# Another fixed order of the steps in a decoder layer on one core

## The chip, the cores and the metric

The kernel runs on one core of a Trainium2 chip. The metric is device time in microseconds. The program has one launch, and its time is that of the one core. An execution took 318.66 us as the median of three (317.96 to 319.34).

The engines are named as in the profile: PE is TensorE's matmul queue, PEld its weight loads, DVE is VectorE, ACT is ScalarE, POOL is GpSimd and SP is SyncE, which here only starts transfers.

## The reference

Input `x` is 8 batches of 128 tokens with 128 features, in float32; `ctx` has the same shape. A layer norm follows each of three parts, and each adds its input back:

```
x = layernorm(x + attn(x))           # depthwise conv (7 taps) -> sigmoid * tanh -> decay scan
                                     #   -> out_w -> + residual -> RMS norm
x = layernorm(x + xattn(x, ctx))     # 16 heads of 8 features, causal softmax, Wq Wk Wv Wp
x = layernorm(x + ffn(x))            # three routed linears (gate, up, down), top 2 of 8 experts,
                                     #   inner width 512; silu(gate) * up, then down
```

Every expert is computed for every token and weighted by the router's coefficients, zero for all but two.

## The kernel before

A tile is one batch: 128 tokens by 128 features. There are 8 tiles. All products of the experts are made in three matmuls on pairs of high and low halves: each float32 operand is split into a part that fits TensorE's faster float32 form and the rest.

The program has no dynamic scheduling. `schedule()` builds one list of steps, `plan`, and each engine walks it from start to end and issues its own part of each step. So the list sets the order of the work on every engine, and an engine that waits in one step holds back every later step of its own. Waits are on semaphores, and the order does not change what waits for what, with one exception: `job_before` (line 420) takes the buffers of the scores in PSUM in turn, by the order of the jobs `K`, `Q`, `S` and `ST` in the list. From the eighth job on they all use one pair of banks, so each such job waits until the one before it has been read.

The steps are short names:

- `GC`, `C1`: the depthwise convolution on PE, 7 taps for one half of the batches (4 tiles) in `GC`; each `C1` is one tap of the gate or of the candidate (`C1` 0 to 6, 7 to 13) of the second half. The candidate of the first half is computed on DVE (line 993). `DC` makes the diagonal matrices of the last seven taps on ACT; it waits for `C1` 6.
- `GT` h: tanh on ACT, then on DVE the gating (line 1022) and four decay scans (line 1024). `O` h: the product with `out_w` (line 779), the residual on DVE (line 1038) and the squares on ACT (line 634). `N1`, `N1A`, `N1B`: the two norms, with the inverse roots on POOL (lines 492 and 493) and the scaling on DVE (line 1047, four instructions, and line 1069, four). `X1`: the transposes of the result.
- `W` c: one of 12 pieces of the experts' weights, 512 KB each. SP loads it into one of three slots, ACT casts it to its high half (line 590), and POOL (line 507), or DVE for c = 2, 5, 7, 8 and 11 (line 981), makes the low half. The slot is then free, and SP loads piece c + 3 into it (line 454).
- `K`, `KE`, `Q`, `QE` u: the keys and queries of two tiles on PE (lines 717 and 719), then the split into halves, ACT (line 582) and DVE (line 965). `Q` may start once `KE` of the same pair is through on DVE, as both use one pair of banks.
- For each tile t: `V` values, `VM` its masked form on POOL, `S` t p the scores of half the heads, with DVE's maximum (line 1075), `NM` the maxima's halves, `A` their transposes into the queries (line 1094 on DVE), `ST` t p the scores again, transposed, with exp on ACT (line 645) and the causal select on POOL (line 540), `PV` t p the product with the values, and with it DVE's reciprocal (line 1099) after p = 1, `WO` the output product, `N2` its norm, `X2` the transpose, `LG` the routers' logits and the top 2 on DVE.
- For each tile t of the experts: `XE` k scales the tile's tokens by four experts' coefficients on POOL (line 557), `T` k transposes them (line 869), ACT and DVE make the halves (lines 662 and 1156). `G` t e and `U` t e are three matmuls each (line 893). After the last `G` and `U`, ACT and DVE make the inner activations (lines 668, 1162, 1170), `IT` transposes them (line 903), `L` and `LL` are the router of the down product, `D` t half c its three matmuls each (line 941), and `F` the last norm and the result.

The list has two parts. `EARLY` (line 59) is written out by hand: the first layer part for the first half of the tiles, the weights, tile 0 of the attention, and the start of tile 1. After it the list follows the experts' order (`expert_plan`, line 89), counted in units of one `G`, `U` or `D`, 24 in a tile. The steps of the attention of the next tiles are put in at their due positions: `TILE_AT` (line 63) holds, for 16 steps of a tile, a position between 0 and 24, `PAIR_AT` (line 64) the same for `K`, `KE`, `Q`, `QE`. `SPAN` (line 65) maps the positions of tiles 1 and 2 to other stretches, and `BRANCH_AT` (line 66) holds absolute positions for the second half of the first layer part (`GT`, `O`, `N1`, `N1A`, `N1B`, `X1`). Steps with a position at or before the count are put ahead of the next unit.

Of the kernel before, what the change touches and what calls it, by code (L numbers as in the profile page):

```python
# [55 lines left out]

EARLY = [('WM', 9), ('GC',), ('AX',), ('GT', 0), ('W', 0), ('W', 1), ('O', 0), ('RD',), ('N1', 0), ('C1',), ('C1',), ('C1',), ('K', 0), ('C1',), ('C1',), ('W', 2), ('C1',), ('C1',), ('N1A', 0), ('N1B', 0), ('W', 3), ('DC',), ('KE', 0), ('V', 0), ('C1',), ('C1',), ('X1', 0), ('C1',), ('Q', 0), ('VM', 0), ('W', 4), ('QE', 0), ('W', 5), ('C1',), ('S', 0, 0), ('S', 0, 1), ('W', 6), ('C1',), ('NM', 0), ('V', 1), ('W', 7), ('A', 0), ('W', 8), ('ST', 0, 0), ('ST', 0, 1), ('C1',), ('VM', 1), ('PV', 0, 0), ('W', 9), ('PV', 0, 1), ('WO', 0), ('W', 11), ('N2', 0), ('X2', 0), ('W', 10), ('LG', 0), ('S', 1, 0), ('XE', 0), ('XE', 1), ('C1',), ('T', 0), ('S', 1, 1), ('T', 1), ('XE', 2), ('XE', 3), ('NM', 1), ('V', 2), ('A', 1)]

TILE_AT = [1.0, 6, 3, 4.5, 7.5, 10, 11, 12.5, 12.5, 14, 15, 16.5, 17.5, 20.0, 18.0, 20.5]
PAIR_AT = [6.5, 6.5, 8.5, 9.5]
SPAN = {1: (-2.0, 10.0), 2: (8.0, 25.0)}
BRANCH_AT = [-3.5, 7.6, 9.0, 12.0, 16.0, 17.9]


def before_tiles():

    taps = iter(range(2 * TAPS))
    for step in EARLY:
        yield step if step != ("C1",) else ("C1", next(taps))


def tile_plan(t):


    nxt = t + 1
    steps = [("A", t), ("VM", nxt), ("ST", t, 0), ("ST", t, 1), ("PV", t, 0), ("PV", t, 1), ("S", nxt, 0), ("WO", t),  # L80
             ("S", nxt, 1), ("N2", t), ("NM", nxt), ("X2", t), ("LG", t), ("V", t + 2), ("XE", 4 * t),
             ("XE", 4 * t + 1)]
    steps = [(at, step) for at, step in zip(TILE_AT, steps) if step[0] == "XE" or step[1] < B]
    if t % TP == TP - 1 and nxt < B:
        steps += list(zip(PAIR_AT, [("K", nxt // TP), ("KE", nxt // TP), ("Q", nxt // TP), ("QE", nxt // TP)]))
    return steps
# [42 lines left out]
def schedule():  # L129
# [24 lines left out]
    for t in range(1, B):  # L154

        start, end = SPAN.get(t, (per_tile * (t - 2), per_tile * (t - 1)))
        attention += [(start + (end - start) * at / per_tile, step) for at, step in tile_plan(t)]

    attention += list(zip(BRANCH_AT, [("GT", 1), ("O", 1), ("N1", 1), ("N1A", 1), ("N1B", 1), ("X1", 1)]))
    attention.sort(key=lambda x: x[0])  # L160
# [1138 lines left out]
```

## Time and profile before

| | value |
|---|---|
| median of 3 executions | 318.66 us |
| the profiled execution: its time | 319.34 us |
| its span in the profile | 317.6 us |
| mean granted clock of TensorE over the span | 0.923 |
| PE, DVE, ACT, POOL busy | 284.1, 198.8, 85.8, 106.1 us |

Time outside the span is 1.74 us in the profiled execution. A granted clock of 1.00 is TensorE's upper level of 2.4 GHz, 0.50 is 1.2 GHz. Busy time of PE includes matmuls at either level, so a busy PE is not a fast one. The chain of the work that ended last is, by the profile's own count, 74% PE, 16% DVE, 3% without anything to wait for, 2% each POOL and ACT.

The stretches differ. Up to about 66 us the first layer part, tile 0 of the attention and the weights run; PE has long waits there. From about 76 us the experts of tile 0 run beside the attention of tiles 1 and 2. From about 115 us to about 310 us PE has no wait that lasts.

### The profile page before, as it was taken

The page shows a single profiled execution, that of the slowest core. Times are in us where ns is not written, and L with a number is a line of the kernel's source. Part 1 is how long each engine was busy: PE and PEld are TensorE (multiplying, and loading weights), DVE is VectorE, ACT ScalarE, POOL GpSimd, SP SyncE. Part 2 cuts the span into 40 slices and gives each one's busy share as a digit, 9 for nine tenths or more (in the row PEclk, how much of TensorE's full clock was granted, in tenths as well). Part 3 has the DMA queues.
Part 4 walks back from the last instruction along what each step waited for, and adds up shares of the span by engine and source line. Part 5 has one row for each costly group of instructions (what it writes and reads, how often), then busy time and mean ns, then how long its engine had stood idle before and what let it go on. Part 6 is the DMA issues. An engine that isn't in the chain of part 4 may idle for free.

```text
span 317.6 us, 4970 instructions
## 1 busy us (share of the span) xinstructions
PE 284.1 (89%) x1899; PEld 206.0 (65%) x1899; DVE 198.8 (63%) x550; ACT 85.8 (27%) x150; POOL 106.1 (33%) x120
## 2 busy tenths in 40 slices
PE   6549978477987989999999999999999999999992
PEld 2235544244765758787876777777778778788771
DVE  4985573664157667548774963696568748653374
ACT  3603646113221612421141115211411312221010
POOL 4562755542202740640334036003602420410001
PEclk9958976655699999999999999999999999999999
DMA  7932254000000000000000000000000000000000
GB/s 220 343 106 83 75 178 155 0 2 0 1 2 0 3 0 3 0 2 0 2 8 2 1 10 0 0 2 8 3 0 2 8 2 0 11 1 10 0 0 17
DMA packets 5553, 10.03 MB, mean 32 GB/s; under 512 B 917, under 2 KB 3349, under 8 KB 5525
## 3 DMA queue, kind: packets, MB, share of 16 engines
q1 hardware_dynamic: 4666, 8.77, 8.4%
q10 hardware_dynamic: 864, 0.94, 0.9%
q8 instruction: 15, 0.25, 0.3%
q14 instruction: 8, 0.07, 0.1%
HBM read 9.19 MB, written 0.52 MB: 31 GB/s over the span
## 4 chain that ended last, share of the span: by engine, by line
PE 74%; DVE 16%; issue 3%; POOL 2%; ACT 2%; DMA 1%; POOLq 0%; SPq 0%; DVEq 0%
PE PS L893 26%; PE PS L941 13%; PE PS L717 5%; PE PS L869 5%; PE PS L710 4%; PE PS L825 3%; PE PS L802 3%; PE PS L836 3%; PE PS L797 2%; DVE CAND L1024 2%; PE PS L839 2%; PE PS L814 2%; DVE ROOM L1205 2%; PE PS L916 2%; DMA XT<-x_t 1%
## 5 line engine op out<-in xcount | busy, mean ns | idle before, releaser
L893 PE MATMUL PS<-WH,XH 128*128 128x512 f32 x128 | 57.7, 451 | 0.0
L557 POOL TENSOR_TENSOR ROOM<-X,CGU 128x512 f32<-128x512 f32 x32 | 33.2, 1040 | 58.7 <-DVE CGU L1149 38.5
L893 PE MATMUL PS<-WH,XL 128*128 128x512 f32 x128 | 51.2, 400 | 0.0
L893 PE MATMUL PS<-WL,XH 128*128 128x512 f32 x128 | 51.1, 399 | 0.0
L1156 DVE TENSOR_TENSOR XL<-PS,XH 128x512 fp32r<-128x512 f32 x32 | 22.0, 687 | 30.6 <-ACT XH L662 30.4
L662 ACT CAST XH<-PS 128x512 fp32r<-128x512 f32 x32 | 18.8, 586 | 58.7 <-PE PS L869 58.7
L893 PEld LDWEIGHTS PS<-WH,XL 128*128 128x128 f32 x128 | 24.4, 190 | 5.8
L893 PEld LDWEIGHTS PS<-WH,XH 128*128 128x128 f32 x128 | 24.3, 190 | 5.0 <-issue 0.6
L893 PEld LDWEIGHTS PS<-WL,XH 128*128 128x128 f32 x128 | 24.7, 193 | 2.4
L492 POOL TENSOR_SCALAR ZR<-ZMV 128x1 f32<-128x1 f32 x8 | 2.4, 300 | 70.3 <-DVE ZMV L1111 70.3
L540 POOL TENSOR_SCALAR_AFFINE_SELECT PT<-PT 128x1024 f32<-128x1024 f32 x16 | 18.1, 1134 | 22.3 <-ACT PT L645 22.3
L710 PE MATMUL PS<-XT,DIAG 128*128 128x512 f32 x42 | 24.9, 726 | 0.3 <-ACT DIAG L605 0.3
L941 PE MATMUL PS<-WH,ITH 128*128 128x512 f32 x56 | 25.1, 448 | 0.0
L869 PE MATMUL PS<-ID,ROOM 128*128 128x128 f32 x128 | 20.7, 287 | 2.2 <-POOL ROOM L557 1.8
L1205 DVE SCALAR_TENSOR_TENSOR ROOM<-PS,CD,ROOM 128x128 f32<-128x128 f32 x56 | 19.6, 351 | 4.1 <-PE PS L941 2.3
L941 PE MATMUL PS<-WH,ITL 128*128 128x512 f32 x56 | 22.2, 396 | 0.0
L869 PEld LDWEIGHTS PS<-ID,ROOM 128*128 128x128 f32 x128 | 16.7, 148 | 8.5 <-POOL ROOM L557 3.4
L941 PE MATMUL PS<-WL,ITH 128*128 128x512 f32 x56 | 22.1, 395 | 0.0
L1075 DVE TENSOR_REDUCE NM<-PS 128x8 f32<-128x1024 f32 x16 | 19.4, 1212 | 3.1 <-PE PS L802 3.0
L645 ACT ACTIVATE PT<-PS 128x1024 f32<-128x1024 f32 x16 | 16.3, 1025 | 12.8 <-PE PS L825 12.8
L507 POOL TENSOR_TENSOR WL<-ROOM,WH 128x1024 fp32r<-128x1024 f32 x7 | 16.9, 2418 | 3.4 <-ACT WH L590 3.4
L719 PE MATMUL PS<-AUX 128*128 128x256 f32 x32 | 15.9, 496 | 0.0
(165 smaller groups left out, 512.7 us busy)
## 6 DMA issues: line engine op xcount, KB each, us to landing
ROOM<-w_gate SPq DMA_DIRECT2D x4, 512.0 KB, 8.4
ROOM<-w_up SPq DMA_DIRECT2D x4, 512.0 KB, 4.0
ROOM<-w_down SPq DMA_DIRECT2D x4, 512.0 KB, 4.6
RO<-rows SPq DMA_DIRECT2D x1, 516.0 KB, 7.8
X<-x_tok ACTq DMA_DIRECT2D x1, 512.0 KB, 3.9
XT<-x_t SPq DMA_DIRECT2D x2, 256.0 KB, 6.2
CT<-ctx_t SPq DMA_DIRECT2D x1, 512.0 KB, 5.8
y_out<-ROOM SPq DMA_DIRECT2D x8, 64.0 KB, 1.5
```

The lines of the kernel that those rows point to most:

```text
L507: g.tensor_tensor(WL[:, w, o:o + WCH], RAW[:, c % WBUF, :], WH[:, w, o:o + WCH].bitcast(F32), ALU.subtract).then_inc(w_lo[c % WBUF], 1)
L540: g.affine_select(out=v, in_=v, compare_op=ALU.is_ge, fill=0.0, base=0, pattern=[[0, 2 * NG], [1, P]], channel_multiplier=-1).then_inc(p_s ...
L557: g.tensor_tensor(XE[:, k % 2, :, :], X[:, t, None, :].broadcast_to([P, 4, P]), CGU[:, t, r, 4 * q:4 * q + 4, None].broadcast_to([P, 4, P] ...
L645: s.activation(PT[:, 2 * p:2 * p + 2, :, :].rearrange("k s g q -> k (s g q)"), PS[:, b:b + 2, :].rearrange("k s c -> k (s c)"), ACT.Exp).t ...
L662: s.copy(XH[:, r, q * 512:q * 512 + 512], PS[:, turn_bank(k), :]).then_inc(f_h, 1)
L710: return mm(PS[:, bank, :].rearrange("p (b t) -> p b t", b=HB), DIAG[:, k, :], XT[:, HB * h:HB * h + HB, k:k + P], start=k == 0, stop=k == ...
L869: last = transpose(PS[:, turn_bank(k), e * P:(e + 1) * P], XE[:, k % 2, e, :], ID[:, :])
L893: last = mm(PS[:, product_bank(t, r), :], a[:, r, cut], w[:, r, e * I:(e + 1) * I], start=e == 0 and n == 0, stop=e == E - 1 and n == 2)
L941: last = mm(PS[:, down_bank(t, half), :], a[:, cut], w[:, 2, o:o + 512], start=c == 0 and n == 0, stop=c == IC - 1 and n == 2)
L1075: v.tensor_reduce(NM[:, 2 * p:2 * p + 2, :], PS[:, b:b + 2, :] .rearrange("q s (g k) -> q s g k", g=NG), AX_X, ALU.max, negate=True)\
L1156: v.tensor_tensor(XL[:, r, c], PS[:, turn_bank(k), :], XH[:, r, c].bitcast(F32), ALU.subtract)\
L1205: ins = v.scalar_tensor_tensor(YD[:, e % 2, :], PS[:, down_bank(t, half), j * P:(j + 1) * P], CD[:, e:e + 1], src, ALU.mult, ALU.add)
```

## The change

Only the five tables change. No instruction is added or removed, and the text below the tables stays as it is.

```diff
-EARLY = [('WM', 9), ('GC',), ('AX',), ('GT', 0), ('W', 0), ('W', 1), ('O', 0), ('RD',), ('N1', 0), ('C1',), ('C1',), ('C1',), ('K', 0), ('C1',), ('C1',), ('W', 2), ('C1',), ('C1',), ('N1A', 0), ('N1B', 0), ('W', 3), ('DC',), ('KE', 0), ('V', 0), ('C1',), ('C1',), ('X1', 0), ('C1',), ('Q', 0), ('VM', 0), ('W', 4), ('QE', 0), ('W', 5), ('C1',), ('S', 0, 0), ('S', 0, 1), ('W', 6), ('C1',), ('NM', 0), ('V', 1), ('W', 7), ('A', 0), ('W', 8), ('ST', 0, 0), ('ST', 0, 1), ('C1',), ('VM', 1), ('PV', 0, 0), ('W', 9), ('PV', 0, 1), ('WO', 0), ('W', 11), ('N2', 0), ('X2', 0), ('W', 10), ('LG', 0), ('S', 1, 0), ('XE', 0), ('XE', 1), ('C1',), ('T', 0), ('S', 1, 1), ('T', 1), ('XE', 2), ('XE', 3), ('NM', 1), ('V', 2), ('A', 1)]
-TILE_AT = [1.0, 6, 3, 4.5, 7.5, 10, 11, 12.5, 12.5, 14, 15, 16.5, 17.5, 20.0, 18.0, 20.5]
-PAIR_AT = [6.5, 6.5, 8.5, 9.5]
-SPAN = {1: (-2.0, 10.0), 2: (8.0, 25.0)}
-BRANCH_AT = [-3.5, 7.6, 9.0, 12.0, 16.0, 17.9]
+EARLY = [('WM', 9), ('GC',), ('AX',), ('GT', 0), ('W', 0), ('O', 0), ('RD',), ('N1', 0), ('W', 1), ('C1',), ('C1',), ('C1',), ('C1',), ('C1',), ('C1',), ('C1',), ('K', 0), ('N1A', 0), ('W', 2), ('N1B', 0), ('W', 3), ('DC',), ('KE', 0), ('C1',), ('C1',), ('X1', 0), ('C1',), ('V', 0), ('Q', 0), ('QE', 0), ('VM', 0), ('W', 4), ('W', 5), ('C1',), ('S', 0, 0), ('S', 0, 1), ('W', 6), ('NM', 0), ('C1',), ('V', 1), ('A', 0), ('W', 7), ('W', 8), ('C1',), ('ST', 0, 0), ('ST', 0, 1), ('VM', 1), ('PV', 0, 0), ('W', 9), ('PV', 0, 1), ('WO', 0), ('W', 11), ('N2', 0), ('W', 10), ('X2', 0), ('LG', 0), ('S', 1, 0), ('XE', 0), ('XE', 1), ('C1',), ('T', 0), ('S', 1, 1), ('T', 1), ('XE', 2), ('XE', 3), ('NM', 1), ('V', 2), ('A', 1)]
+TILE_AT = [2.0, 4, 4, 5.5, 10.0, 10, 11, 11.5, 12.5, 14, 15, 16.5, 17.5, 19.5, 20.0, 20.5]
+PAIR_AT = [6.5, 7, 7.5, 8]
+SPAN = {1: (-1.5, 10.0), 2: (7, 24)}
+BRANCH_AT = [0, 7.6, 10.5, 12, 18, 19.9]
```

What the tables give, as excerpts of the list before (B) and after (A), worked out from the functions above. First the stretch from the last `A` of `EARLY` to the end of tile 0 of the experts:

```
B  A1 GT1 ST1,0 G0,0 ST1,1 VM2 G0,1 T2 K1 KE1 PV1,0 G0,2 Q1 QE1 PV1,1 G0,3 T3 S2,0 G0,4 WO1 S2,1
A  A1 GT1 G0,0 VM2 ST1,0 G0,1 T2 ST1,1 K1 KE1 G0,2 Q1 QE1 G0,3 T3 PV1,0 PV1,1 S2,0 G0,4 WO1 S2,1
B  U0,0 XE5 A2 N11 U0,1 U0,2 T4 XE6 ST2,0 U0,3 ST2,1 N1A1 U0,4 VM3 U0,5 T5 XE7 PV2,0 U0,6 U0,7 IT0
     PV2,1 S3,0 N1B1
A  U0,0 XE4 XE5 A2 U0,1 VM3 ST2,0 U0,2 T4 XE6 N11 ST2,1 U0,3 N1A1 U0,4 U0,5 T5 XE7 U0,6 PV2,0 PV2,1
     S3,0 U0,7 IT0 WO2 S3,1
```

Then a later tile with keys and queries (the pair 2; pair 3 has the same order):

```
B  U1,0 A3 U1,1 LL0 U1,2 T8 XE10 ST3,0 U1,3 U1,4 ST3,1 U1,5 T9 XE11 VM4 U1,6 K2 KE2 U1,7 PV3,0
     D0,0,0 T10 Q2 D0,0,1 QE2 PV3,1 D0,0,2 S4,0
A  U1,0 U1,1 LL0 A3 U1,2 T8 XE10 U1,3 VM4 ST3,0 U1,4 U1,5 T9 XE11 ST3,1 U1,6 K2 KE2 U1,7 Q2 QE2
     D0,0,0 T10 D0,0,1 PV3,0 PV3,1 D0,0,2 S4,0
```

The tiles between have the same moves without `K`, `KE`, `Q`, `QE`.

## Rows read from the trace of the kernel before

**Rows 1.** The page's part on transfers: count, KB each, us from issue to landing.
```profile
ROOM<-w_down SPq DMA_DIRECT2D x4, 512.0 KB, 4.6
```
**Rows 2.** Busy us (instructions) by stretch: PE, PEld, DVE, ACT, POOL; clock, DMA, GB/s.
```profile
40.00:50.00 10.00, 7.14 (x45) 4.31 (x44) 8.46 (x10) 4.26 (x5) 3.83 (x2) 0.68 0.57 184
...
60.00:70.00 10.00, 7.68 (x29) 3.96 (x29) 6.06 (x20) 2.00 (x4) 5.42 (x4) 0.50 0.01 2
...
80.00:90.00 10.00, 9.28 (x65) 7.41 (x63) 1.92 (x2) 1.74 (x3) 2.32 (x2) 0.77 0.00 1
...
190.00:210.00 20.00, 20.00 (x174) 15.26 (x173) 11.51 (x23) 6.75 (x9) 5.48 (x5) 1.00 0.00 1
```
**Rows 3.** Instructions in time (start, us, engine): scans, and what ran beside and behind.
```profile
21.47 1.22 PE L779 MATMUL PS<-OW,CAND 128*128 128x128 f32 x4 [1.62 <-DVE CAND L1024]
...
14.12 7.61 DVE L1024 TENSOR_TENSOR_SCAN CAND<-DEC,GATE 128x128 f32<-128x128 f32 x4
...
75.81 1.37 DVE L1024 TENSOR_TENSOR_SCAN CAND<-DEC,GATE 128x128 f32<-128x128 f32 x4
...
16.26 4.87 POOL L507 TENSOR_TENSOR WL<-ROOM,WH 128x1024 fp32r<-128x1024 f32 x2
```
**Rows 4.** The same view: step N1's scaling for both halves, and XE on POOL.
```profile
26.66 1.14 DVE L1047 SCALAR_TENSOR_TENSOR Y<-Y,RS,RO 128x128 f32<-128x128 f32 x4 [2.93 <-POOL RS L493]
...
106.45 2.66 DVE L1047 SCALAR_TENSOR_TENSOR Y<-Y,RS,RO 128x128 f32<-128x128 f32 x4 [1.54 <-POOL RS L493]
...
106.30 1.04 POOL L557 TENSOR_TENSOR ROOM<-X,CGU 128x512 f32<-128x512 f32 x1
```
**Rows 5.** The same view: step N1B's scaling and the low half of piece 3.
```profile
32.35 3.06 DVE L1069 TENSOR_SCALAR Y<-Y,MV,RSTD 128x128 f32<-128x128 f32 x4 [1.49 <-POOL RSTD L493]
...
32.20 2.35 POOL L507 TENSOR_TENSOR WL<-ROOM,WH 128x1024 fp32r<-128x1024 f32 x1
```
**Rows 6.** The same view: after the queries of pair 0.
```profile
41.47 1.22 DVE L981 TENSOR_TENSOR WL<-ROOM,WH 128x1024 fp32r<-128x1024 f32 x1
42.84 2.50 DVE L1075 TENSOR_REDUCE NM<-PS 128x8 f32<-128x1024 f32 x2 [0.16 <-PE PS L802]
...
39.18 1.11 ACT L582 ACTIVATE LOW<-PS,CO 128x1024 fp32r<-128x1024 f32 x1 [1.68 <-PE PS L719]
```
**Rows 7.** The same view: routers' step of tile 0 and the low half of piece 10.
```profile
62.08 2.20 DVE L1130 TENSOR_TENSOR DV<-V 128x2 f32<-128x2 f32 x1
...
61.92 2.34 POOL L507 TENSOR_TENSOR WL<-ROOM,WH 128x1024 fp32r<-128x1024 f32 x1 [2.31 <-ACT WH L590]
```
**Rows 8.** The same view: pair 1's queries, then pair 2's path from keys to queries.
```profile
87.83 0.67 PE L717 MATMUL PS<-X1T,WQ 128*128 128x256 f32 x2 [0.72 <-DVE KS L965]
...
140.12 0.60 PE L717 MATMUL PS<-X1T,WQ 128*128 128x256 f32 x2
...
138.49 1.23 DVE L965 TENSOR_TENSOR KS<-PS,LOW 128x1024 fp32r<-128x1024 f32 x1 [2.80 <-ACT LOW L582]
...
137.27 1.11 ACT L582 ACTIVATE LOW<-PS,CO 128x1024 fp32r<-128x1024 f32 x1 [2.31 <-PE PS L719]
```
**Rows 9.** The chain that ended last (start, us): 18 matmuls, six units.
```profile
294.55 4.41 PE PS L893 x18
```
**Rows 10.** Instructions in time: end of tile 0 of the experts.
```profile
114.00 0.66 PE L903 MATMUL PS<-ID,ROOM 128*128 128x128 f32 x4 [0.86 <-DVE ROOM L1170]
...
113.25 0.69 DVE L1170 SCALAR_TENSOR_TENSOR ROOM<-ROOM,PS 128x512 f32<-128x512 f32 x1 [1.05 <-PE PS L893]
...
106.66 1.03 ACT L645 ACTIVATE PT<-PS 128x1024 f32<-128x1024 f32 x1
```
**Rows 11.** The same view: LL of tile 1, its last DVE instruction, QSA's length.
```profile
161.10 0.22 PE L922 MATMUL PS<-ID,LT 8*128 8x8 f32 x1
...
160.50 0.69 DVE L1094 TENSOR_TENSOR QSA<-PS,QS 128x512 fp32r<-128x512 f32 x1
...
164.04 0.17 DVE L1195 TENSOR_TENSOR CD<-DC 128x8 f32<-128x8 f32 x1
```

## The prediction

> **What bounds the kernel now.** I read the stretches first: in each, the reader is to compare PE's busy time with the stretch and to look at the granted clock. From 190 to 210 us PE is busy for all of it at clock 1.00, so there PE's own work sets the pace and any new gap in it is added to the time [rows 2]. From 60 to 70 us PE is busy for 7.68 of 10 us, but at 0.50, the 1.2 GHz level; from 40 to 50 for 7.14 at a mean of 0.68; from 80 to 90 the mean is 0.77 [rows 2]. So the front, up to the first `XE` on POOL at 66.2 us, is a chain of waits between engines. Then I read the engines' instructions in order of time, since a change of order is judged by who stands behind whom: durations, and what ended the idle time before each. What the reader is to see there is that four scans of DVE took 7.61 us beside POOL's two low halves, and 1.37 us without them [rows 3].
>
> **The sum.** I walked the new list through all engines, with the durations of the trace and its times as scale. The terms are added against the profiled execution (span 317.6, time 319.34 us).
>
> *First layer part.* `W` 1 now stands behind `N1` 0. POOL's two low halves run from 16.26 to 21.1; one stays, ending at 18.7. Scans 2 to 4 are then through by 19.6, and `O` 0's products end at 20.9, not 22.7: 1.8 us won [rows 3]. It is lost at once. The squares end 1.8 us earlier and the inverse root at 24.7, where POOL goes straight on with `W` 1 (2.35 us), before DVE, one semaphore later, starts the scaling. Twice the trace shows DVE caught so: the scaling took 2.66 us beside POOL's `XE` against 1.14 [rows 4], and `N1B`'s took 3.06 with POOL's low half begun 0.15 us ahead [rows 5]. So `N1`'s scaling ends 1.1 us behind `W` 1, at 28.2, against 27.8. `N1A` gains as `W` 2 goes behind it, but that low half (1.22 [rows 6]) then holds POOL's inverse root; this root comes at 32.5 against 32.2, `W` 3 covers `N1B` as before, and `X1` is 0.3 later. If DVE got in first at `N1`, this part would be 2.0 better; the other end is 2.35 worse, if POOL took two turns. I take +0.3.
>
> *Pair 0's queries.* All seven gate taps now stand ahead of `K` 0, two more behind it, and then PE has nothing until `X1` at about 35.5, a gap of up to 3.7 us that taps filled before. I expect the clock to fall there: it fell in 40 to 50 us though PE was busy for 7.14 us [rows 2]. A tap and `V` 0 now stand ahead of `Q` 0. At 1.2 GHz until about 40 us, `Q` 0 ends at 41.6 and not 39.15, where ACT's `LOW` began [rows 6]: +2.1 beyond the 0.3. With the clock up it would be +0.3. The Trainium skill, page "TensorE: Matmul & The Clock Gate", section "What's actually happening", lets the clock fall after an idle stretch and rise after a sustained busy one; the fall within 40 to 50 came with PE mostly busy. Were full idleness needed, this term would be the low end and the sum some 2 us less.
>
> *Pieces 4 and 5.* `QE` 0 stands ahead of `W` 4 on ACT, which so idles until 41.6. `W` 4's high half ends at 43.8, POOL's low half runs 43.8 to 46.15, and DVE's low half of piece 5 is held behind it, to 47.4; DVE's maxima of `S` 0,0 stand behind that. They start at 47.4, not 42.84 [rows 6]: a further +2.2 (zero if DVE and POOL did not collide and piece 5 was early, 2.35 at most). Further on: `C1` 12 ahead of `ST` 0,0 costs 0.8 at the low level where it filled a wait; `V` 1's tap, which hid, gives 0.7 back; the products of `PV` 0 run at the low level, +0.6. Piece 10 is moved ahead of `X2`: its low half now holds `N2`'s last instruction for 2.3 us instead of the routers' subtraction, which took 2.20 [rows 7]; with its own 0.16 that is +0.2 net. The loads that SP reissues behind `W` 1, 4, 5 and 6 are up to 6 us later; with 4.6 us to landing [rows 1] the last piece is cast by about 61.6, and `XE` 0 needs it at 71: hidden. Front: 0.3 + 2.1 + 2.2 + 0.8 - 0.7 + 0.6 + 0.2 = **+5.5**, ends +0.5 and +8.
>
> *From `A` 1 to `S` 2,1.* `G` 0,0 no longer waits for DVE's sum in `A` 1, as `ST` 1,0 is behind it: -0.8. `K` 1 stands right behind `ST` 1,1, whose exp takes 1.03 [rows 10]: +1.1. `Q` 1 waits for `KE` 1 with one unit in between, where `PV` 1,0 and a unit stood and the gap was 0.72 [rows 8]: +1.0. Later gaps of 0.5 go. **+0.8** (ends -0.8, +2).
>
> *End of tile 0.* `N1` 1's root now stands on POOL behind `VM` 3, a select and `XE` 6, so it comes at 110.1 instead of 106.4, and the scaling [rows 4] ends at 113.1 instead of 109.1. On DVE behind it in order: `N1A` 2.0, `T` 5's half 0.7, and now also `PV` 2,1's reciprocal 1.25 and `S` 3,0's maxima 1.25 ahead of the inner product of `U` 0,7, 0.7: it ends at 119.0. PE, which did `PV` 2,1 and `S` 3,0 (2.7 us) early, stands at `IT` 0 from 115.1: a gap of 3.9 where it was 0.86 [rows 10]. Net of the order, PE is **+3.0** at `V` 4 (ends 1 and 4.5). Behind such a gap I expect the clock to fall; 3.4 us of work at half speed is **+1.7** (ends 0 and 3.4).
>
> *Pairs 2 and 3.* `Q` 2 was started 1.63 us after ACT's and DVE's split of the keys began on DVE, without a wait [rows 8]. PE's last slot of `K` ends 0.2 us ahead of ACT's `LOW` (137.27), and DVE's `KS` ends at 139.7 [rows 8]: 2.65 us, plus 0.15 to the next matmul. Before, a unit, `PV` 3,0, a unit and a `T` lay in it; now one unit, 4.41 / 6 = 0.73 us [rows 9]. The gap is 2.1. `K` itself stands one unit behind `ST` 3,1's exp, and ACT's cast of `T` 9 is ahead of it: 0.3. Twice 2.4 = **+4.8**. No cover is at hand: PE is full there [rows 2], and its queue is in order. Ends: 3.4 and 5.2.
>
> *`A` behind `LL`.* DVE's chain of `LL` ended at 164.2, 3.1 us behind 161.1; about 1.0 of it was one instruction beside POOL's `XE`. Behind it now the query sum, 0.69 [rows 11]: 2.8 us where PE has 2.6 of other work. 0.2 in each of five tiles, **+1.0** (ends 0 and 5, if the `XE` still collides).
>
> Sum: 5.5 + 0.8 + 3.0 + 1.7 + 4.8 + 1.0 = 16.8. The span becomes 334.4 and the execution 336.1; the median of before lies 0.7 below its profiled execution, so 335.5.
>
> **Rivals.**
> A. *The front does not lose.* DVE gets in first at `N1`, the clock stays up over `Q` 0, and the front term is about 0: 330. For it: the won 1.8 us is real in [rows 3]. Against it: [rows 4, 5] show POOL first both times.
> B. *The new gaps cost clock too.* After each gap of 2.1 to 2.4 us at pairs 2 and 3 the clock falls as it did in 40 to 50 us; 1.7 for each, 3.4: 339. Against it: the short gaps of before in the same region (0.86 [rows 10]) left it at 1.00.
> C. *Faster, through the clock from 60 to 85 us.* PE is busy there for some 19 us at half speed [rows 2]. With denser work ahead, and `G` 0,0 earlier, the clock could stay up: at most -9.6. With the front's gains kept (1.8, 0.8 and the 2.04 of [rows 7]; -4.6) and its loss of 5.5 gone, that is 16.8 - 5.5 - 9.6 - 4.6 = -2.9: 315.8. It decides in the stretch 60 to 70: a clock near 1.00 there. Against it: PE waits there for the routers' chain on DVE, which the order does not shorten.
> D. *The moves inside the experts' region do not reach PE*, as the split of the keys is shorter than I read or slack hides it, and the front is even: 319. Against it: the split is read directly from [rows 8].
>
> **How the numbers follow.** My forecast 0.52, A 0.20, B 0.18, C 0.04, D 0.06. The time is that of the forecast, 335.5. The range 327 to 341 takes in A and B and most of the ends of the terms. What can be told from no change is about 0.5%, 1.6 us. Faster by more: C, 0.04. Within: most of D, 0.04. Slower: 0.92.
>
> **What would show it.** Scans 2 to 4 on DVE end by 19.7 us; `N1`'s scaling takes over 3 us instead of 1.14; the maxima of `S` 0,0 start at 46 to 48 us; `XE` 0 starts at 70 to 73 us; PE idles about 2 us before `Q` 2 and `Q` 3, released by DVE's `KS`, and 3 to 4 us before `IT` 0, released by the inner product; 0.2 us or less before `ST` in later tiles. The prediction is wrong if the gaps before `Q` 2 and 3 are under 1 us, or if `XE` 0 starts before 68 us.

## The result, and the profile after

The changed kernel took 339.58 us, the median of 4 runs (336.73 to 340.37), against 319.0 of the kernel before on the same chip: a ratio of 1.063, 95% interval 1.056 to 1.070. The profiled execution took 336.19 us with a span of 334.5. The forecast was 335.5 for the median and 336.1 for the profiled execution, the range 327 to 341. So the direction and the range held, the profiled execution lies on the forecast, and the median is 4 us above it. That the profiled execution agrees to 0.1 us is luck: it was the fastest of the five, and two terms of the sum missed by nearly 3 and by 5 us, in opposite directions. Executions of one kernel differ by some us, the slower ones at a lower mean granted clock, and the medians here take in all of them.

First the page of the kernel after: busy time (share) and instructions by engine, granted clock in 40 slices of 8.4 us in tenths of full speed, and the chain that ended last.

```profile
PE 282.5 (84%) x1899; PEld 206.7 (62%) x1899; DVE 200.2 (60%) x550; ACT 85.6 (26%) x150; POOL 105.5 (32%) x120
...
PEclk9959995565899968999999999999999999999998
...
PE 63%; DVE 24%; ACT 5%; POOL 3%; issue 3%; DMA 1%; POOLq 0%; SPq 0%; DVEq 0%
```

PE does the same 1899 matmuls in nearly the same busy time, 282.5 us against 284.1; the span is 16.9 longer. So PE waits more, and DVE's share of the chain rose from 16 to 24%.

The stretches: busy us (instructions) of PE, PEld, DVE, ACT, POOL, then clock, DMA share, GB/s.

```profile
30.00:44.00 14.00, 10.19 (x52) 6.06 (x52) 8.62 (x14) 6.92 (x11) 9.24 (x6) 1.00 0.27 85
40.00:50.00 10.00, 5.82 (x31) 2.75 (x30) 7.75 (x9) 4.54 (x5) 5.64 (x2) 0.93 0.43 138
...
110.00:120.00 10.00, 6.90 (x92) 4.90 (x91) 7.94 (x19) 1.22 (x2) 4.13 (x5) 1.00 0.01 2
120.00:130.00 10.00, 9.48 (x42) 7.18 (x43) 5.97 (x16) 1.93 (x4) 1.94 (x4) 0.66 0.00 1
190.00:210.00 20.00, 18.54 (x110) 14.51 (x109) 12.59 (x47) 5.34 (x10) 8.93 (x11) 1.00 0.02 5
```

From 190 to 210 us PE was busy for all 20 us before [rows 2], now for 18.54. From 120 to 130 the clock fell. From 30 to 44 us it stayed at 1.00, and in 40 to 50 it was 0.93, where the kernel before had 0.68. The latter is not the work of the new order: in `x_early`, with the same front, it was 0.68 there, and in `x_tables`, with the old one, 0.93 (both below).

The front, instructions in order of time (start, duration, engine, line; in brackets the idle time before it and what ended it):

```profile
16.62 3.40 DVE L1024 TENSOR_TENSOR_SCAN CAND<-DEC,GATE 128x128 f32<-128x128 f32 x4
...
25.09 2.36 POOL L507 TENSOR_TENSOR WL<-ROOM,WH 128x1024 fp32r<-128x1024 f32 x1
25.24 3.15 DVE L1047 SCALAR_TENSOR_TENSOR Y<-Y,RS,RO 128x128 f32<-128x128 f32 x4 [2.93 <-POOL RS L493]
...
35.22 1.01 PE L788 MATMUL PS<-ID,Y 128*128 128x128 f32 x4 [2.21 <-DVE Y L1069]
...
40.70 1.22 DVE L965 TENSOR_TENSOR QS<-PS,LOW 128x1024 fp32r<-128x1024 f32 x1 [3.06 <-ACT LOW L582]
41.69 5.64 POOL L507 TENSOR_TENSOR WL<-ROOM,WH 128x1024 fp32r<-128x1024 f32 x2 [2.69 <-ACT WH L590]
42.58 2.54 DVE L981 TENSOR_TENSOR WL<-ROOM,WH 128x1024 fp32r<-128x1024 f32 x1 [0.66 <-ACT WH L590]
45.05 2.34 DVE L1075 TENSOR_REDUCE NM<-PS 128x8 f32<-128x1024 f32 x2
...
62.55 2.28 DVE L1116 TENSOR_SCALAR X<-Y,ZMV,ZR 128x128 f32<-128x128 f32 x1 [0.80 <-POOL ZR L493]
...
66.84 0.16 DVE L1130 TENSOR_TENSOR DV<-V 128x2 f32<-128x2 f32 x1
```

The scans end at 20.02 us instead of 21.73 [rows 3]; 19.6 was forecast. The collisions of DVE and POOL are as forecast: the scaling of `N1` 3.15 us instead of 1.14 [rows 4], begun 0.15 behind POOL; piece 5 on DVE 2.54 instead of 1.22 [rows 6]; `N2`'s last instruction 2.28, and with it the routers' subtraction down from 2.20 to 0.16 [rows 7]. `N1B` is unchanged, as forecast. The maxima started at 45.05, though, not at 47.4: the gap before `X1` was 2.21 us and not 3.7, the clock did not fall, and DVE's split of `Q` 0 began at 40.70 us, 0.4 later than before, where the forecast had 2.4. The first `XE` started at 68.93 us, 2.7 later than before, where the forecast had 5.5.

The end of tile 0 and, below it, the waits of the steady stretch:

```profile
112.24 2.65 DVE L1047 SCALAR_TENSOR_TENSOR Y<-Y,RS,RO 128x128 f32<-128x128 f32 x4 [1.93 <-POOL RS L493]
...
119.75 0.68 DVE L1170 SCALAR_TENSOR_TENSOR ROOM<-ROOM,PS 128x512 f32<-128x512 f32 x1
...
120.48 1.12 PE L903 MATMUL PS<-ID,ROOM 128*128 128x128 f32 x4 [3.58 <-DVE ROOM L1170]
...
137.64 0.48 DVE L1192 TENSOR_SCALAR DC<-RO,DIF,DP 128x8 f32<-128x8 f32 x2
137.99 1.04 POOL L557 TENSOR_TENSOR ROOM<-X,CGU 128x512 f32<-128x512 f32 x1 [3.52 <-PE PS L869]
138.16 0.89 DVE L1195 TENSOR_TENSOR CD<-DC 128x8 f32<-128x8 f32 x1
139.09 0.69 DVE L1094 TENSOR_TENSOR QSA<-PS,QS 128x512 fp32r<-128x512 f32 x1
...
139.83 0.66 PE L825 MATMUL PS<-QSA,KS 32*128 32x128 f32 x8 [1.23 <-DVE QSA L1094]
...
144.23 0.70 PE L717 MATMUL PS<-CT,WK 128*128 128x256 f32 x2 [0.23 <-ACT PT L645]
149.32 0.67 PE L717 MATMUL PS<-X1T,WQ 128*128 128x256 f32 x2 [1.93 <-DVE KS L965]
...
213.71 0.67 PE L717 MATMUL PS<-X1T,WQ 128*128 128x256 f32 x2 [1.93 <-DVE KS L965]
```

`IT` 0 waits 3.58 us where it waited 0.86 [rows 10], and the four transposes behind it take 1.12 instead of 0.66, at the low clock. `Q` 2 and `Q` 3 wait 1.93 each, where they had no wait [rows 8]. And five times, from 139.83 to 268.41, the first matmuls of `ST` wait 1.23 or 1.22 us for the query sum; 0.2 was forecast. The rows above that wait show what held the sum: `CD`, the last of the `LL` chain on DVE, took 0.89 us instead of 0.17 [rows 11], as `XE` on POOL had begun 0.17 us earlier. In the kernel before the same collision fell on the pair of instructions ahead of `CD`:

```profile
130.35 1.22 DVE L1192 TENSOR_SCALAR DC<-RO,DIF,DP 128x8 f32<-128x8 f32 x2
```

So the chain is as long as it was: 2.83 us on DVE for tile 0, from 128.94 to 131.77 before and from 136.22 to 139.05 after.

### The profile page after: what moved, and what is told of

It is laid out like the page before. It is cut to its first block, busy times and chain, and to the rows that moved or that the text cites. A ratio compares the mean times of both kernels' runs of the same rounds, so it can differ in the third digit from the quotient of the medians.

```text
span 334.5 us, 4965 instructions
## 1 busy us (share of the span) xinstructions
PE 282.5 (84%) x1899; PEld 206.7 (62%) x1899; DVE 200.2 (60%) x550; ACT 85.6 (26%) x150; POOL 105.5 (32%) x120
## 4 chain that ended last, share of the span: by engine, by line
PE 63%; DVE 24%; ACT 5%; POOL 3%; issue 3%; DMA 1%; POOLq 0%; SPq 0%; DVEq 0%
PE PS L893 21%; PE PS L941 13%; PE PS L717 4%; PE PS L869 3%; PE PS L825 3%; PE PS L802 2%; PE PS L836 2%; PE PS L839 2%; PE PS L797 2%; DVE NM L1075 2%; PE PS L916 2%; DVE Y L1047 2%; ACT PT L645 2%; DVE CD L1195 1%; DMA XT<-x_t 1%
## 5 line engine op out<-in xcount | busy, mean ns | idle before, releaser
L1156 DVE TENSOR_TENSOR XL<-PS,XH 128x512 fp32r<-128x512 f32 x32 | 21.9, 686 | 28.6 <-ACT XH L662 28.6
L540 POOL TENSOR_SCALAR_AFFINE_SELECT PT<-PT 128x1024 f32<-128x1024 f32 x16 | 17.4, 1092 | 22.7 <-ACT PT L645 22.7
L710 PE MATMUL PS<-XT,DIAG 128*128 128x512 f32 x42 | 23.8, 705 | 0.0
L1205 DVE SCALAR_TENSOR_TENSOR ROOM<-PS,CD,ROOM 128x128 f32<-128x128 f32 x56 | 19.6, 351 | 4.1 <-PE PS L941 2.2
L492 POOL TENSOR_SCALAR R<-M 128x1 f32<-128x1 f32 x8 | 1.5, 191 | 61.4 <-DVE M L1218 61.4
L869 PEld LDWEIGHTS PS<-ID,ROOM 128*128 128x128 f32 x128 | 16.8, 148 | 6.5 <-POOL ROOM L557 1.4
L507 POOL TENSOR_TENSOR WL<-ROOM,WH 128x1024 fp32r<-128x1024 f32 x7 | 18.7, 2680 | 4.0 <-ACT WH L590 4.0
```

Source lines behind the costliest of these rows:

```text
L507: g.tensor_tensor(WL[:, w, o:o + WCH], RAW[:, c % WBUF, :], WH[:, w, o:o + WCH].bitcast(F32), ALU.subtract).then_inc(w_lo[c % WBUF], 1)
L540: g.affine_select(out=v, in_=v, compare_op=ALU.is_ge, fill=0.0, base=0, pattern=[[0, 2 * NG], [1, P]], channel_multiplier=-1).then_inc(p_s ...
L710: return mm(PS[:, bank, :].rearrange("p (b t) -> p b t", b=HB), DIAG[:, k, :], XT[:, HB * h:HB * h + HB, k:k + P], start=k == 0, stop=k == ...
L869: last = transpose(PS[:, turn_bank(k), e * P:(e + 1) * P], XE[:, k % 2, e, :], ID[:, :])
L1156: v.tensor_tensor(XL[:, r, c], PS[:, turn_bank(k), :], XH[:, r, c].bitcast(F32), ALU.subtract)\
L1205: ins = v.scalar_tensor_tensor(YD[:, e % 2, :], PS[:, down_bank(t, half), j * P:(j + 1) * P], CD[:, e:e + 1], src, ALU.mult, ALU.add)
```

## The experiments

Times are medians; each ratio is against runs of the kernel before on the same chip (median 318.45 to 319.66). "Before" or "after" names the kernel that is edited. Where lines are added to `schedule()`, the line numbers below it are up to 5 higher.

The kernels edited from after ran in other rounds than after itself. By their ratios to the kernel before, `y_pair`, `y_a`, `y_n1` and `y_all` lie 2.5, 4.7, 4.0 and 10.5 us below after (by plain medians 3.3, 4.8, 4.0 and 10.5). With both intervals each is known to about 2.8 us, so that of `y_pair` is not clear of zero by its time alone.

**The two halves of the change.** The kernel before with only the new `EARLY`, and with only the other four tables:

```diff
 # x_early
-EARLY (old)
+EARLY (new)
```

> The kernel before with the new EARLY alone. Theory 1 (the loss is a sum of queue waits, each in its own place): only the front is late; the first XE starts 2.5 to 5.5 us later than before (66.2), everything from the first G on keeps its order, so 321.5 to 324.5 us. Theory 2 (the front and the clock in it carry most of the loss, the later moves are hidden in PE's slack): 330 us or more.

```diff
 # x_tables
-TILE_AT = [1.0, 6, 3, 4.5, 7.5, 10, 11, 12.5, 12.5, 14, 15, 16.5, 17.5, 20.0, 18.0, 20.5]
-PAIR_AT = [6.5, 6.5, 8.5, 9.5]
-SPAN = {1: (-2.0, 10.0), 2: (8.0, 25.0)}
-BRANCH_AT = [-3.5, 7.6, 9.0, 12.0, 16.0, 17.9]
+TILE_AT = [2.0, 4, 4, 5.5, 10.0, 10, 11, 11.5, 12.5, 14, 15, 16.5, 17.5, 19.5, 20.0, 20.5]
+PAIR_AT = [6.5, 7, 7.5, 8]
+SPAN = {1: (-1.5, 10.0), 2: (7, 24)}
+BRANCH_AT = [0, 7.6, 10.5, 12, 18, 19.9]
```

> The kernel before with the other four tables new and EARLY as it was. Theory 1: the gaps at the end of tile 0 (about 5 us), before Q 2 and Q 3 (2 x 2.2) and before ST in five tiles (5 x 1.2) remain, so about +14 to +16: 333 to 335 us, with XE 0 at 66 us. Theory 2: under 327 us.

The new `EARLY` alone: 320.71, ratio 1.008 (1.005 to 1.012), a little under the first theory. The other tables alone: four executions, 332.76 and 333.55 at mean clocks of 0.934 and 0.935, and 339.18 and 341.62 at 0.907 and 0.896. The first two lie 14.7 us above the kernel before (median 318.45), at the lower end of the first theory's 333 to 335; the other two are 6 us and more above them at a lower clock, so no ratio is given for the four together. So 2.3 us come from the front and about 14.7 from the tables, 17.0 in all, close to the 16.9 by which the profiled execution of after is longer. The 3.4 us by which after's median lies above its profiled execution are not in that sum.

In `x_early` the first `XE` starts at 68.72, 2.5 later than before, but its span is 318.3, only 0.7 longer. Of the 1.8 given back, 1.2 are back when PE reaches `A` 1 (74.67 against 73.36 us). First before, then `x_early`:

```profile
70.00:75.00 5.00, 2.88 (x14) 2.09 (x12) 2.90 (x6) 1.75 (x3) 1.04 (x1) 0.50 0.00 0
```

```profile
70.00:75.00 5.00, 3.19 (x23) 2.39 (x22) 2.90 (x6) 2.34 (x4) 2.85 (x3) 0.84 0.00 0
```

With 23 instead of 14 matmuls in these 5 us and a clock of 0.84 instead of 0.50, PE makes good part of a late front. That is a small share of what the third rival hoped for. The profiled front of `x_tables`, whose `EARLY` is the old one, had its first `XE` at 64.47, 1.7 earlier than the kernel before, with slices of clock at 0.9 for longer. So one execution's front is known to no better than 2 us. Over all traces the difference stands: with the old `EARLY` (before, `x_tables`, `g_q`, `g_a`, `best1`, `best2`) the first `XE` starts between 64.47 and 67.95 us, mean 66.6; with the new one (after, `x_early`, `y_pair`, `y_a`, `y_n1`, `y_all`) between 68.46 and 69.72, mean 69.0. That is +2.4, and none of the six reached the forecast's 70 us.

**Pair of keys and queries, undone in the kernel after.**

```diff
 # y_pair, after
-PAIR_AT = [6.5, 7, 7.5, 8]
+PAIR_AT = [6.5, 6.5, 8.5, 9.5]
```

> The changed kernel with the old PAIR_AT. A unit and a T more stand between K and Q of pairs 2 and 3 (1.15 us), pair 1 keeps its order up to Q 1 (only QE 1 moves, behind T 3). Theory 1: the gaps of 1.93 before Q 2 and Q 3 shrink to 0.8 or less, 2.3 us off the changed kernel. Theory 2 (the wait only moves, to S behind QE): the time stays, and S 4,0 and S 6,0 wait.

```profile
150.99 0.67 PE L717 MATMUL PS<-X1T,WQ 128*128 128x256 f32 x2 [0.79 <-DVE KS L965]
```

336.25 us, 2.5 to 3.3 below after; the first theory had 2.3. The wait before `Q` is 0.79 and not zero, since `PV`, which covered it before, now stands later by `TILE_AT`: the pair table alone doesn't carry the cover. And pair 1 got a new wait of 1.17 before the scores of tile 2.

**The query sum behind `LL`, undone in the kernel after.** `A` of tiles 3 to 7 stands one unit earlier, ahead of `LL`:

```diff
 # y_a, after, in tile_plan
-    steps = [(at, step) for at, step in zip(TILE_AT, steps) if ...]
+    steps = [(at - (step[0] == "A" and t > 2), step) for at, step in zip(TILE_AT, steps) if ...]
```

> The changed kernel with A one unit earlier from tile 3 on, so that the query sum is ahead of LL's chain on DVE again. Theory 1: the five gaps of 1.23 us before ST go, 6.1 us off the changed kernel. Theory 2 (DVE is short of time there, so the wait goes to the next T's half or another ST): 2 us or less.

334.79 us, 4.7 below after, between the two theories (6.1, and 2 or less). All five waits before `ST` are gone. In their place four `T` wait 0.58 us for DVE's low half, which now comes behind the sum. So this part had cost more than the forecast's 1.0, by 1 us at the least and by nearly 4 at the best estimate; `g_a` below prices it more closely.

**`N1` of the second half, moved back in the kernel after.**

```diff
 # y_n1, after
-BRANCH_AT = [0, 7.6, 10.5, 12, 18, 19.9]
+BRANCH_AT = [0, 7.6, 9.0, 12, 18, 19.9]
```

> The changed kernel with the position of N1 of the second half at 9.0 again, ahead of VM 3, ST 2,0 and XE 6. Theory 1 (the 3.6 us gap of PE before IT 0 is DVE's backlog, started by POOL's late inverse root, and it makes the clock fall to 0.50 behind it): the scaling starts within 1 us of the squares' end as before, the gap shrinks to 1.0 to 1.5, the clock stays up from 120 to 127 us, 3.5 to 4.5 us off the changed kernel. Theory 2 (PV 2,1 and S 3,0 ahead of U 0,7 are the cause): the gap stays over 2.5 us and the time falls by under 1.5.

335.53 us, 4.0 below after. `IT` 0 waits 1.11 us instead of 3.58, a new wait of 1.84 comes ahead of `T` 5 (the same DVE chain, met earlier), and the clock stays at 1.00 in 110 to 130. From `A` 2 to `ST` 3,0, PE takes 31.21 us instead of 34.27 (106.76 to 137.97, against 105.56 to 139.83). Of these 3.1 us only 0.5 are waits, as what `IT` 0 no longer waits is mostly waited elsewhere; the rest, some 2.5, goes with the clock, for which the forecast had 1.7.

**One move of the front at a time, in the kernel before.**

```diff
 # f_w1, before
-('W', 0), ('W', 1), ('O', 0), ('RD',), ('N1', 0), ('C1',)
+('W', 0), ('O', 0), ('RD',), ('N1', 0), ('W', 1), ('C1',)
```

> The kernel before with W 1 behind N1 0 as the only move. Theory 1 (the port collision only changes its place): scans end near 19.6 to 20, N1's scaling takes over 3 us instead of 1.14, X1 0 starts at 35.2 plus or minus 0.5, the time is within 1 us of before. Theory 2 (the gain of the scans reaches the end): 1.5 to 2 us faster.

```profile
25.10 3.16 DVE L1047 SCALAR_TENSOR_TENSOR Y<-Y,RS,RO 128x128 f32<-128x128 f32 x4 [2.93 <-POOL RS L493]
...
66.57 2.04 POOL L557 TENSOR_TENSOR ROOM<-X,CGU 128x512 f32<-128x512 f32 x2 [1.95 <-DVE CGU L1149]
```

319.6 us, ratio 1.000 (0.998 to 1.003). The scans end at 19.89 us instead of 21.73, the scaling 3.16 instead of 1.14, and the first `XE` comes 0.4 later: the gain and the collision cancel, as the term of +0.3 said.

```diff
 # f_w4, before
-('Q', 0), ('VM', 0), ('W', 4), ('QE', 0), ('W', 5)
+('Q', 0), ('QE', 0), ('VM', 0), ('W', 4), ('W', 5)
```

> The kernel before with QE 0 ahead of VM 0 and W 4 as the only move. Theory 1 (the cost of the front is W 4 and W 5): DVE's low half of piece 5 takes 2.5 us beside POOL's, the first maxima start at 44.8 to 45.2 us instead of 42.8, and about 1.2 to 2.7 of it reach the first XE: 319.7 to 321.2 us. Theory 2 (it is hidden by the taps and the transfers of pieces 7 and 8): within 0.5 us of before.

```profile
42.52 2.54 DVE L981 TENSOR_TENSOR WL<-ROOM,WH 128x1024 fp32r<-128x1024 f32 x1 [0.66 <-ACT WH L590]
44.98 2.34 DVE L1075 TENSOR_REDUCE NM<-PS 128x8 f32<-128x1024 f32 x2
...
69.16 2.04 POOL L557 TENSOR_TENSOR ROOM<-X,CGU 128x512 f32<-128x512 f32 x2 [1.95 <-DVE CGU L1149]
```

321.13 us, ratio 1.006 (1.004 to 1.008). The maxima start 2.1 us later than before and the first `XE` 2.95 later. This one move does what the whole new front does.

**The two later causes alone, in the kernel before.** No experiment above has them without the rest of the tables.

```diff
 # g_q, before, at the end of schedule()'s list
+    for t in (1, 2):
+        for step in (("QE", t + 1), ("Q", t + 1)):
+            plan.remove(step)
+            plan.insert(plan.index(("U", 2 * t - 1, 7)) + 1, step)
```

> The kernel before with Q and QE of pairs 2 and 3 directly behind U 7, one unit after K, and nothing else moved. Theory 1 (a gap of PE in the full stretch is added as it is, and one of 1.9 us also drops the clock in some executions): two gaps of 1.93 before Q, the fastest executions 3.9 us slower than the fastest before, others up to 3.4 us more, with a lower mean clock: median 323 to 326 us. Theory 2 (the gap alone, no clock): 3.9 us slower in all, spread as before.

```diff
 # g_a, before
+    for t in range(3, 8):
+        for step, behind in ((("A", t), ("LL", t - 3)), (("ST", t, 0), ("U", t - 2, 3)),
+                             (("ST", t, 1), ("XE", 4 * t - 1))):
+            plan.remove(step)
+            plan.insert(plan.index(behind) + 1, step)
```

> The kernel before with A of tiles 3 to 7 behind LL, ST 0 one unit later and ST 1 behind T's XE, as in the changed kernel, and nothing else moved. Theory 1 (each gap is LL's chain on DVE up to its last addition, held by POOL's XE for 0.7 us, and the query sum behind it): five gaps of 1.2 before ST and one or two of 0.23 before K, 6.1 to 6.6 us slower, 325 us; gaps of 1.2 leave the clock at 1.00, so the spread stays as before. Theory 2 (the wait came from the other moves of the changed kernel, VM ahead of ST or XE behind V): under 3 us.

PE's waits, the first of each kind, of `g_q` and then of `g_a`:

```profile
140.25 0.67 PE L721 MATMUL PS<-X1T,WQ 128*128 128x256 f32 x2 [1.93 <-DVE KS L969]
```

```profile
130.69 1.10 POOL L562 TENSOR_TENSOR ROOM<-X,CGU 128x512 f32<-128x512 f32 x1 [1.15 <-PE PS L874]
...
130.92 0.89 DVE L1200 TENSOR_TENSOR CD<-DC 128x8 f32<-128x8 f32 x1
...
132.58 0.66 PE L830 MATMUL PS<-QSA,KS 32*128 32x128 f32 x8 [1.28 <-DVE QSA L1099]
```

`g_q`: 323.96, ratio 1.016 (1.011 to 1.020), two waits of 1.93. In its profile the clock stayed up behind both, so it doesn't settle what the clock adds. `g_a`: 326.28, ratio 1.022 (1.019 to 1.026), five waits of 1.22 to 1.28 and again `CD` held for 0.89 us. Each cause alone makes the kernel before slower by about the size of its waits: 4.3 us (waits of 3.9) and 6.6 us (6.6).

**The three repairs together, in the kernel after.** The edits of `y_pair`, `y_a` and `y_n1` in one kernel, no other:

> The kernel after with all three edits together: the old `PAIR_AT`, `A` of tiles 3 to 7 one unit earlier, and `N1` at 9.0. Against the kernel after's 339.6 the three gave 3.3, 4.8 and 4.0 by themselves. Theory 1: the three misplacements are apart in time and add up, 12.1: 327.5, and what is left over the kernel before is the front (2 to 3 us), the waits before `T` that came with two of the edits (0.58 x4 and 1.84) and the wait of 1.17 before `S` 2,0. In the trace there is no wait before `ST` in later tiles, 0.8 before `Q` 2 and `Q` 3, and 1.1 before `IT` 0. Theory 2: part of each gain was clock that one kernel keeps once only, or a wait that returns when another goes (each edit shifts DVE's order for the next step): under 9 us together, 331 or more. Theory 3: without any wait over 1.9 us the clock also stays up in every execution, more than the sum: 325 or less, and a spread of executions under 1 us.

```profile
115.33 0.63 PE L869 MATMUL PS<-ID,ROOM 128*128 128x128 f32 x4 [1.85 <-DVE XL L1156]
121.66 0.66 PE L903 MATMUL PS<-ID,ROOM 128*128 128x128 f32 x4 [1.11 <-DVE ROOM L1170]
...
139.96 0.63 PE L869 MATMUL PS<-ID,ROOM 128*128 128x128 f32 x4 [0.57 <-DVE XL L1156]
...
147.38 0.67 PE L717 MATMUL PS<-X1T,WQ 128*128 128x256 f32 x2 [0.79 <-DVE KS L965]
```

329.11 us, 10.5 below after; theory 1 had 327.5, theory 2 at least 331. So they add up but for 0.8 us by the ratios and 1.6 by the medians. The time is nearer to the first theory, but with 2.8 us of uncertainty it doesn't exclude the second. Theory 3 fell: the executions spread from 328.13 to 333.29 us, at mean clocks from 0.939 to 0.911. The waits are those of the single runs. It is still 3% over the kernel before.

**Two attempts at a better order, in the kernel before.**

```diff
 # best1
+    for step, behind in ((("ST", 1, 0), ("G", 0, 0)), (("A", 2), ("U", 0, 1)), (("IT", 0), ("PV", 2, 1))):
 # best2
+    for step, behind in ((("ST", 1, 0), ("G", 0, 0)), (("ST", 1, 1), ("G", 0, 1)), (("IT", 0), ("PV", 2, 1))):
+        plan.remove(step)
+        plan.insert(plan.index(behind) + 1, step)
```

> The kernel before with three moves to fill waits of PE: ST 1,0 behind G 0,0 (wait 0.78), A 2 behind U 0,1 (wait 1.36), IT 0 behind PV 2,1 (wait 0.86). Theory 1 (each of these waits is covered by the unit put in, and nothing else moves): 2.2 to 2.8 us faster than before, 316 us. Theory 2 (the order only moves the waits on, as the last of DVE is what is late there): under 1 us.

> The kernel before with ST 1,0 and ST 1,1 each one unit later (behind G 0,0 and G 0,1) and IT 0 behind PV 2,1; A 2 stays. Theory 1 (the waits of 0.78 before ST 1,0 and of 0.86 before IT 0 go, and nothing is behind them on DVE): 1.2 to 1.8 us faster than before. Theory 2 (the exp of ST 1,1 now lies ahead of K 1 and takes back what is won): within 0.7 us of before.

`best1` was slower: 324.48, ratio 1.015 (1.011 to 1.019), which neither theory had. `A` 2's sum now stands behind `N1`'s scaling on DVE:

```profile
107.14 1.83 DVE L1050 SCALAR_TENSOR_TENSOR Y<-Y,RS,RO 128x128 f32<-128x128 f32 x4 [3.03 <-POOL RS L496]
108.88 0.68 DVE L1097 TENSOR_TENSOR QSA<-PS,QS 128x512 fp32r<-128x512 f32 x1
```

The scaling waits for POOL's root, and the sum with it; PE then waits 3.59 us for the sum, and behind that wait the clock falls:

```profile
110.00:114.00 4.00, 3.69 (x21) 2.76 (x20) 2.01 (x10) 2.05 (x2) 1.36 (x2) 0.66 0.01 4
114.00:118.00 4.00, 4.00 (x40) 2.90 (x38) 0.69 (x1) 0.58 (x1) 3.50 (x5) 0.50 0.01 2
```

`best2` leaves `A` 2 where it is: 317.86 us (12 runs), ratio 0.995 (0.993 to 0.998). It is 0.5% faster than the kernel before, at the bound of what can be told from no change, and the fastest order found here. What it takes away are the waits of 0.78 before `ST` 1,0 and of 0.86 before `IT` 0.

## Why the prediction was right, and where it was not

By its own steps, with the shift of the profiled execution:

| term | forecast | measured |
|---|---|---|
| front, to the first `XE` | +5.5 | +2.7 |
| `A` 1 to `S` 2,1 (measured from the first `XE`) | +0.8 | -0.7 |
| end of tile 0, with its clock | +4.7 | +5.7 |
| pairs 2 and 3 | +4.8 | waits of 4.3 |
| `A` behind `LL` | +1.0 | waits of 6.15 |
| sum | 16.8 | 18.2 by these rows; the span grew by 16.9 |

The third row: PE reached `A` 2 at 105.56 us against 103.56, and `G` 1,5 at 132.29 against 124.35, with `V` 4 (0.2 to 0.3 us) now ahead of it. The last two rows are waits read from the trace. From there to the end the span grew by 9.2 us, less than their 10.45, and that is why the column exceeds the span. For instance, from the `LL` of tile 1 to that of tile 2 it is 28.6 us instead of 28.0 though a wait of 1.23 lies in it. PE's busy time there is 27.38 us instead of 28.00 for the same work. The ends of matmuls are modelled, so what a wait of this kind really costs isn't read better than that; `y_a` and `g_a`, at 4.7 and 6.6 us, price it from outside.

*Front: the step that failed is the clock.* The forecast let it fall in the gap before `X1` and priced `Q` 0 at +2.1, with what hung on it (the +0.8 and +0.6 of work at the low level, the maxima at 47.4). The gap was 2.21 us, as PE's work ahead of it lasted to 33.0 us and not to 31.8, and the clock stayed at 1.00. What was forecast did occur in two of the six traces with this front: in `y_a` and `y_all` the clock fell to 0.50 in 36 to 38 us, and the maxima came at 46.19 and 46.46. So even then it cost 1.1 to 1.4 us and not 2.1, and the forecast took for certain, and at too high a price, what happens in some executions only. The collision at piece 5, +2.2, is confirmed alone in `f_w4` (2.1), and the cancelling of gain and collision at `N1` in `f_w1`. The first rival, in which the front doesn't lose, had one of its two conditions met, the clock over `Q` 0, but not the other: the scaling took 3.15 us, and the front lost. The third rival, the faster one, fell by its own sign: the clock from 60 to 70 us was 0.50 as before.

*`A` 1 to `S` 2,1: sign wrong, size small.* `Q` 1's wait rose from 0.72 to 1.93 and `K` 1 got 1.12, as forecast. But other waits went. Most of the 0.7 us was won ahead of the stretch that the forecast meant: PE reached `A` 1 2.1 us later than before and `S` 2,1 2.0 later, and between the first `XE` and `A` 1 the clock came up, 0.74 in 70 to 75 us where it was 0.50. `x_early` shows this part.

*End of tile 0: right, 1 us low.* The wait at `IT` 0 (3.58; forecast 3.9), its releaser, the inner product at 119.75 (119.0), and the fall of the clock behind it (0.66 in 120 to 130) are all in the trace; `y_n1` takes the long wait and the fall away together.

*Pairs 2 and 3: right, for the waits.* Two waits of 1.93 and two of 0.23 against 2.1 and 0.3; `g_q` shows the same alone.

*`A` behind `LL`: a term sized five times too small, and the largest miss.* The walk took 1.0 us off the chain of `LL`, on the ground that one instruction had stood beside POOL's `XE` before and would not now. One did again: `CD` was held in each of the five tiles, and the chain kept its length. With nothing taken off, the prediction's own numbers give the wait that was measured: 3.1 us of chain and 0.69 of sum, less 2.6 of PE's work, are 1.2 in each tile. The upper end of the term, 5, was meant for that case and is still below the measured 6.15.

The collisions in the front and in this term are each an instruction of DVE beside one of POOL. The Trainium skill, page "SBUF — State Buffer", section "Who interferes with whom", says that a DVE instruction with two inputs in SBUF contends with a GpSimd instruction that reads SBUF. The trace agrees: `CD`, with both inputs in SBUF, took 0.89 us beside `XE`, while the query sum, whose first input is in PSUM, took its usual 0.69 us beside the next POOL instruction.

*The median.* The forecast for the profiled execution is 0.1 off and the median of the others is 4 us off. The executions of after go from 336.19 us at a mean clock of 0.925 to 340.37 at 0.910, in that order but for ties, so their time goes with TensorE's clock. The second rival said that the clock falls behind the gaps of the pairs, 339 in all. In the profile of after it did not. In those of `y_a` and `y_n1` it did, once each, behind waits of the same 1.93 us. First `y_a` behind `Q` 3, then `y_n1` behind `Q` 2:

```profile
213.00:216.00 3.00, 2.87 (x9) 2.44 (x9) 0.58 (x1) 0.00 (x0) 0.00 (x0) 0.55 0.00 0
216.00:219.00 3.00, 3.00 (x18) 2.20 (x16) 0.60 (x1) 1.70 (x2) 0.00 (x0) 0.88 0.00 0
```

```profile
147.00:150.00 3.00, 2.55 (x8) 2.13 (x9) 0.90 (x2) 0.00 (x0) 0.00 (x0) 0.60 0.00 0
```

Five traces have these two waits at full clock (after, `x_tables`, `y_a`, `y_n1`, `g_q`), and the clock fell behind two of the ten. So that rival is right in some executions and not in others. That it makes up the 4 us of the median is not shown: the slower executions of after have no trace. In `y_pair`, with waits of 0.79 there, the four executions lie within 2.0 us of each other, against 4.2 in after. But `y_all`, with the same 0.79, spreads over 5.2 us, and the kernel before, without such waits, over 3.3 us in the same round (317.42 to 320.70). So the spread has at least one other source. The front is a candidate, as its clock differs from trace to trace, but no run separates it, and the cause of the median's 4 us stays open.

The fourth rival, that the moves don't reach PE, fell with `x_tables`.

## What to carry to other kernels

Where PE is full, an instruction of another engine that is ordered closer behind its source costs PE nearly the whole difference, and so does cover that is moved away: look for what stood between source and user before, and count it in units of PE's work. When a term depends on whether two engines collide, a small shift of the order doesn't settle that they don't; take the end with the collision wherever the trace of before shows one at that step. And a sum that comes out right says little of its terms: here +5.5 and +1.0 were +2.7 and, in waits, +6.15, and it took the trace's rows and edits undone one at a time to tell them apart.

## What the runs showed of the hardware

Behind the same wait of 1.93 us, with PE busy on both sides, TensorE's granted clock stayed at 1.00 in eight cases and fell to 0.55 to 0.60 over the next 3 us in two. Behind waits of 3.58 to 3.60 us it fell in all five traces that have one (after, `x_tables`, `y_pair`, `y_a`, `best1`). Before `X1` it fell with gaps of 3.24 us (`y_a`) and 2.08 us (`y_all`) and stayed up with 2.21, 2.31, 2.74 and 2.88 us (after, `y_n1`, `y_pair`, `x_early`), so in these traces the length of the gap alone doesn't tell.

A DVE instruction of 128x8 elements, 0.17 us by itself, took 0.89 us when POOL had begun an `XE` 0.17 us earlier, and ended with it (139.05 and 139.03 us). When the order shifts a little, the delay moves to a neighbour and the chain keeps its length, 2.83 us before and after.

The same front also goes differently from execution to execution: with the old `EARLY` the four scans took 7.61 us (before, `g_q`) or 5.5 (`g_a`, `x_tables`, `f_w4`), starting later, and ended between 21.73 and 22.17 us in each.
